# A two-layer recurrence (GRU, then a coupled oscillator): VectorE's intermediates in PSUM, its work reordered, unread products left out

## The edit

Squares (sq) go to a PSUM bank of their own; those sums that VectorE itself writes (base, pacc, praw) go to slices of a second bank, while the ones that GpSimd writes stay in SBUF. The order of VectorE's instructions changes. The two 128-column products into the unread bank before stages 2 and 3 are left out.

```diff
-        p0, praw = sb("p0", [P, W]), sb("praw", [P, W])
+        p0 = sb("p0", [P, W])
 
         t, t2 = sb("t", [P, W]), sb("t2", [P, W], f16)
         t1 = t[:, :].bitcast(mybir.dt.bfloat16)[:, 1 : 2 * W : 2]
-        sq, cub = sb("sq", [P, W]), sb("cub", [P, W])
+        cub = sb("cub", [P, W])
 
         xb, drive = sb("xb", [P, W]), sb("drive", [P, W])
 
@@ -129,17 +129,25 @@
         sp0 = {s: sb(f"sp0_{s}", [P, W]) for s in (2, 3)}
         sq0 = {s: sb(f"sq0_{s}", [P, W]) for s in (2, 3)}
 
-        base = {s: [sb(f"base{s}_{r}", [P, W]) for r in range(s + 1)] for s in (1, 2, 3)}
-
-        pacc0, pq0 = sb("pacc0", [P, W]), sb("pq0", [P, W])
-        pacc = [sb(f"pacc_{r}", [P, W]) for r in range(3)]
+        base_by_pool = {s: [sb(f"base{s}_{r}", [P, W]) for r in range(2)] for s in (2, 3)}
+
+        pacc0, pq0, pacc_by_pool = sb("pacc0", [P, W]), sb("pq0", [P, W]), sb("pacc_by_pool", [P, W])
 
 
         ps_first, ps_other = pb("ps_c_first"), pb("ps_c_other")
         ps_c = [ps_first, ps_other, ps_other, ps_other]
 
         ps_r, ps_z, ps_h, ps_i = pb("ps_r"), pb("ps_z"), pb("ps_h"), pb("ps_i")
-        ps_unread = pb("ps_unread")
+        ps_sq, ps_dve = pb("ps_sq"), pb("ps_dve")
+
+
+        kept = iter(ps_dve[:, j * W : (j + 1) * W] for j in range(8))
+        base = {1: [next(kept), next(kept)],
+                2: [b[:, :] for b in base_by_pool[2]] + [next(kept)],
+                3: [b[:, :] for b in base_by_pool[3]] + [next(kept), next(kept)]}
+        pacc = [pacc_by_pool[:, :], next(kept), next(kept)]
+        praw = next(kept)
+        sq = ps_sq[:, 0:W]
 
 
         ld_x0, ld_x, ld_coup, ld_b, ld_state, ld_fb = (sem(k) for k in (
@@ -280,17 +288,17 @@
                     pool.wait_ge(sp0_ready[s], i)
                     if first and s == 2:
                         pool.wait_ge(g0_sdrive, 1)
-                    pool.tensor_tensor(base[s][0][:, :], sp0[s][:, :], sdrive[:, :], ALU.add).then_inc(base_ready[s][0], 1)
+                    pool.tensor_tensor(base[s][0], sp0[s][:, :], sdrive[:, :], ALU.add).then_inc(base_ready[s][0], 1)
                 for s in (2, 3):
                     pool.wait_ge(base_ready[s][0], i)
                     pool.wait_ge(sq0_ready[s], i)
-                    pool.tensor_tensor(base[s][1][:, :], sq0[s][:, :], base[s][0][:, :], ALU.add).then_inc(base_ready[s][1], 1)
+                    pool.tensor_tensor(base[s][1], sq0[s][:, :], base[s][0], ALU.add).then_inc(base_ready[s][1], 1)
                 if last:
                     add_q0(i)
                     return
 
                 pool.wait_ge(pq0_ready, i)
-                pool.tensor_tensor(pacc[0][:, :], pacc0[:, :], pq0[:, :], ALU.add).then_inc(pacc_ready[0], 1)
+                pool.tensor_tensor(pacc[0], pacc0[:, :], pq0[:, :], ALU.add).then_inc(pacc_ready[0], 1)
                 if not first:
                     add_q0(i)
 
@@ -385,12 +393,6 @@
             x_part(ps_i, n_cols, 1, pick_ih)
             bias(ps_h, n_cols, pick_hh)
 
-            def fill_gap():
-
-
-                for _ in range(2):
-                    pe.matmul(ps_unread[:, 0:P], wih1[:, 0, 0:P], wih1[:, 0, 0:P], start=True, stop=True, skip_group_check=True)
-
             def coupling_hi(ps):
 
                 for half in range(HALVES):
@@ -411,8 +413,6 @@
             def body(i, before_last_gru=False, last_gru=False, last=False):
                 first = isinstance(i, int) and i == 1
                 for s in range(4):
-                    if s >= 2:
-                        fill_gap()
                     pe.wait_ge(seed_ready[s], i)
                     pe.wait_ge(t_ready[s], i)
                     coupling_hi(ps_c[s])
@@ -471,7 +471,7 @@
 
                 if s == 0:
                     act.wait_ge(q_ready[0], i)
-                act.activation(sq[:, :], q[s][:, :], ACT.Square, scale=(STEP[s] / 3) ** 0.5).then_inc(sq_ready[s], 1)
+                act.activation(sq, q[s][:, :], ACT.Square, scale=(STEP[s] / 3) ** 0.5).then_inc(sq_ready[s], 1)
 
             def shares_of_p0_and_q0(i):
 
@@ -587,7 +587,7 @@
 
                 dve.wait_ge(sq_ready[s], i)
                 dve.wait_ge(q_ready[s], i)
-                stt(cub[:, :], sq[:, :], SELF[s], q[s][:, :], ALU.subtract, ALU.mult).then_inc(cub_ready[s], 1)
+                stt(cub[:, :], sq, SELF[s], q[s][:, :], ALU.subtract, ALU.mult).then_inc(cub_ready[s], 1)
 
 
             dve.wait_ge(ld_state, 16)
@@ -639,7 +639,7 @@
             def base_term(s, r, i):
 
                 dve.wait_ge(base_ready[s][r], i)
-                return stt(base[s][r + 1][:, :], q[r][:, :], BASE_OF_Q[s][r], base[s][r][:, :]).then_inc(base_ready[s][r + 1], 1)
+                return stt(base[s][r + 1], q[r][:, :], BASE_OF_Q[s][r], base[s][r]).then_inc(base_ready[s][r + 1], 1)
 
             def advance(s, i, dst, dst_ready):
 
@@ -651,7 +651,7 @@
 
                 dve.wait_ge(q_ready[s], i)
                 dve.wait_ge(base_ready[s][s], i)
-                stt(ps_c[s][:, 0:W], q[s][:, :], -SHIFT[s] * UNIT[s], base[s][s][:, :]).then_inc(seed_ready[s], 1)
+                stt(ps_c[s][:, 0:W], q[s][:, :], -SHIFT[s] * UNIT[s], base[s][s]).then_inc(seed_ready[s], 1)
 
             def body(i, before_last_gru=False, last_gru=False, last=False):
                 first = isinstance(i, int) and i == 1
@@ -663,11 +663,13 @@
                     dve.wait_ge(sdrive1_ready, i - 1)
                 else:
                     dve.wait_ge(g0_sdrive1, 1)
-                stt(base[1][0][:, :], p0[:, :], BASE_OF_P0[1], sdrive1[:, :]).then_inc(base_ready[1][0], 1)
+                stt(base[1][0], p0[:, :], BASE_OF_P0[1], sdrive1[:, :]).then_inc(base_ready[1][0], 1)
                 if not first:
                     tanh_rest(0, i)
+                dve.wait_ge(q_ready[0], i)
+                base_term(1, 0, i)
+                if not first:
                     cube(0, i)
-                base_term(1, 0, i)
                 advance(0, i, q[1], q_ready[1])
 
 
@@ -681,49 +683,46 @@
                     dve.wait_ge(m_ready, i)
                     stt(npre[:, :], rh[:, :], 0.5, ps_i[:, 0:W]).then_inc(npre_ready, 1)
 
+                seed(1, i)
                 if not (first or last):
                     twice_r_hn()
-                seed(1, i)
+                tanh_rest(1, i)
                 if not (first or last):
                     gru_candidate()
-                tanh_rest(1, i)
                 cube(1, i)
                 base_term(2, 1, i)
+                base_term(3, 1, i)
                 if first:
                     twice_r_hn()
                     gru_candidate()
                 advance(1, i, q[2], q_ready[2])
 
-
-                base_term(3, 1, i)
                 seed(2, i)
                 base_term(3, 2, i)
                 tanh_rest(2, i)
                 cube(2, i)
                 if not last:
                     dve.wait_ge(pacc_ready[0], i)
-                    stt(pacc[1][:, :], q[1][:, :], P_OF_Q[1], pacc[0][:, :]).then_inc(pacc_ready[1], 1)
+                    stt(pacc[1], q[1][:, :], P_OF_Q[1], pacc[0]).then_inc(pacc_ready[1], 1)
+                    dve.wait_ge(pacc_ready[1], i)
+                    stt(pacc[2], q[2][:, :], P_OF_Q[2], pacc[1]).then_inc(pacc_ready[2], 1)
                 advance(2, i, q[3], q_ready[3])
 
-
-                if not last:
-                    dve.wait_ge(pacc_ready[1], i)
-                    stt(pacc[2][:, :], q[2][:, :], P_OF_Q[2], pacc[1][:, :]).then_inc(pacc_ready[2], 1)
                 seed(3, i)
                 if not last:
+                    dve.wait_ge(q_ready[3], i)
                     dve.wait_ge(pacc_ready[2], i)
-                    stt(praw[:, :], q[3][:, :], P_OF_Q[3], pacc[2][:, :]).then_inc(praw_ready, 1)
+                    stt(praw, q[3][:, :], P_OF_Q[3], pacc[2]).then_inc(praw_ready, 1)
                 tanh_rest(3, i)
-                cube(3, i)
                 if not last:
                     dve.wait_ge(praw_ready, i)
-                    clip(p0[:, :], praw[:, :]).then_inc(p0_ready, 1)
-                advance(3, i, qraw, qraw_ready)
+                    clip(p0[:, :], praw).then_inc(p0_ready, 1)
+                cube(3, i)
                 if not last:
                     dve.wait_ge(sdrive_ready, i)
                     dve.wait_ge(p0_ready, i)
-
                     seed_0().then_inc(seed_ready[0], 1)
+                advance(3, i, qraw, qraw_ready)
 
             loop(dve, body)
             dve.wait_ge(qraw_ready, T)
```

## The program it belongs to

```python
# layer 1, for each t: GRU
r = sigmoid(i_r + h_r); z = sigmoid(i_z + h_z); n = tanh(i_n + r * h_n)
h = (1.0 - z) * n + z * h
# layer 2, for each t: RK4, drive = x + h of this t
def _derivative(q, p, drive, coupling, bias):
    i_couple = jnp.tanh(q) @ coupling.T
    dq = q - q ** 3 / 3.0 - p + drive + i_couple + bias
    dp = EPSILON * (q + ALPHA - BETA * p)
    return (dq, dp)
# dq1..dq4 at q, q + DT/2*dq1, q + DT/2*dq2, q + DT*dq3
q_next = q + DT / 6.0 * (dq1 + 2 * dq2 + 2 * dq3 + dq4)   # then clipped to +-20; p alike
out = x + h + q
```

## The kernel as it stood

| | |
|---|---|
| time, median of 3 (lowest to highest) | 198.72 us (197.66 to 199.28) |
| profiled execution, span | 196.7 us |
| VectorE (DVE) busy | 170.4 us, 87% of the span, 911 instructions |
| TensorE (PE) busy | 154.6 us, 79%, 4228 products |
| ScalarE (ACT) busy | 139.7 us, 71% |
| GpSimd (POOL) busy | 128.2 us, 65% |
| mean granted clock of TensorE | 0.658 of full speed |

### One profiled run, no edit

One profiled execution on the slowest core, in us unless ns is written; L12 is line 12 of the kernel. 1 busy time (PEld: TensorE's weight loads), 2 busy tenths in 40 slices (PEclk: granted clock), 3 DMA queues, 4 the chain that ended last, 5 costly groups with the idle time before them and its releaser, 6 DMA issues.

```text
span 196.7 us, 11844 instructions
## 1 busy us (share of the span) xinstructions
PE 154.6 (79%) x4228; PEld 132.4 (67%) x4228; DVE 170.4 (87%) x911; ACT 139.7 (71%) x776; POOL 128.2 (65%) x422
## 2 busy tenths in 40 slices
PE   0189898999956999988748989998279899988752
PEld 0178787878745778877638777787268778877631
DVE  2699999999965999999938999999389999999994
ACT  5676887787754877877737777777267877787751
POOL 3847687777763677777636777776357777777650
PEclk9999669675755567678555585558555855576855
DMA  4930000000000000000000000000000000000000
GB/s 101 339 159 3 13 12 10 11 4 12 12 10 10 7 7 13 10 10 10 10 3 10 10 10 10 10 10 10 7 10 10 10 10 10 9 4 12 10 8 13
DMA packets 5958, 4.67 MB, mean 24 GB/s; under 512 B 5012, under 2 KB 5140, under 8 KB 5912
## 3 DMA queue, kind: packets, MB, share of 16 engines
q1 hardware_dynamic: 5912, 3.98, 7.0%
HBM read 2.93 MB, written 1.05 MB: 20 GB/s over the span
## 4 chain that ended last, share of the span: by engine, by line
PE 48%; DVE 32%; issue 14%; ACT 2%; DMA 2%; SPq 1%
PE ps_c_other L318 20%; DVE ps_c_other L574 8%; PE ps_c_first L318 8%; PE ps_r L318 6%; PE ps_h L318 4%; DVE cub L574 4%; DVE q L574 4%; DVE base L574 4%; PE ps_i L318 3%; DVE rh L574 3%; DVE npre L574 3%; PE ps_unread L392 2%; PE ps_z L318 2%; DVE t L584 2%; DVE pacc L574 2%
## 5 line engine op out<-in xcount | busy, mean ns | idle before, releaser
L318 PE MATMUL ps_c_other<-t,cp 128*128 128x32 bf16 (+1 forms) x1152 | 54.1, 187 | 13.7 <-DVE ps_c_other L574 11.1
L318 PEld LDWEIGHTS ps_c_other<-t,cp 128*128 128x128 f16 x1152 | 42.6, 103 | 31.4 <-DVE ps_c_other L574 26.7
L470 ACT ACTIVATE t<-q 128x64 f32<-128x64 f32 x97 | 24.8, 256 | 31.2 <-DVE q L574 31.0
L474 ACT ACTIVATE sq<-q 128x64 f32<-128x64 f32 x128 | 31.2, 244 | 4.6 <-DVE q L577 2.1
L283 POOL TENSOR_TENSOR base<-sp,sdrive 128x64 f32<-128x64 f32 x64 | 19.2, 322 | 22.0 <-ACT sp L458 22.0
L574 DVE SCALAR_TENSOR_TENSOR cub<-sq,q 128x64 f32<-128x64 f32 x128 | 31.9, 249 | 1.6
L574 DVE SCALAR_TENSOR_TENSOR base<-q,base 128x64 f32<-128x64 f32 x128 | 32.4, 253 | 0.0
L584 DVE TENSOR_TENSOR t<-t 128x64 f16<-128x64 f32 x128 | 31.6, 247 | 0.2
L574 DVE SCALAR_TENSOR_TENSOR ps_c_other<-q,base 128x64 f32<-128x64 f32 x96 | 30.3, 315 | 0.1
L318 PE MATMUL ps_c_first<-t,cp 128*128 128x32 bf16 (+1 forms) x384 | 17.6, 187 | 13.9 <-issue 11.1
L318 PE MATMUL ps_r<-xhl,wih 128*128 (+1 forms) x384 | 19.1, 189 | 9.3 <-DVE wih L574 9.3
(11 more groups left out here) (89 smaller groups left out, 428.2 us busy)
## 6 DMA issues: line engine op xcount, KB each, us to landing
out_dram<-outb SPq DMA_DIRECT2D x32, 32.0 KB, 1.5
x<-x_dram SPq DMA_DIRECT2D x1, 928.0 KB, 7.8
wih<-wih_dram SPq DMA_DIRECT2D x2, 384.0 KB, 3.4
whh<-whh_dram SPq DMA_DIRECT2D x2, 384.0 KB, 5.6
coup<-coup_dram SPq DMA_DIRECT2D x1, 256.0 KB, 6.0
x<-x_dram SPq DMA_DIRECT2D x1, 96.0 KB, 2.2
h<-cond_dram SPq DMA_DIRECT2D x1, 32.0 KB, 1.9
brow<-biases_dram SPq DMA_DIRECT2D x1, 12.0 KB
```

The source lines that it names most:

```text
L318: return pe.matmul(ps[:, half * B : (half + 1) * B], w[:, k, tile * P : (tile + 1) * P], mov, start=start, stop=True, skip_group_check=True)
L470: act.activation(t[:, :], point[:, :], ACT.Tanh).then_inc(t_ready[s], 1)
L474: act.activation(sq[:, :], q[s][:, :], ACT.Square, scale=(STEP[s] / 3) ** 0.5).then_inc(sq_ready[s], 1)
```

## A guess before measuring

The prediction took one serial recurrence, with VectorE both on the chain and full, to bound the kernel; stage savings of about 0.3 us of a 5.30 us step, over 31 steps, make 9 us: 190 us, range 185.5 to 196.5.

## Measured

The edit cost 1.7% of the run time.

The changed kernel took 201.74 us (median of 4, 201.51 to 202.52) against 198.51 us for the kernel before in the same comparison: a ratio of 1.017, 95% interval 1.013 to 1.021. It is slower, by about 3.2 us. (Both medians are of four executions.)

What follows compares the result with a forecast made beforehand.

Steps and rivals of the forecast that it cites:

- the stage from q1 to q2: Stage of 1.41 us: seed ahead of rh and npre, shorter cub and base save about 0.14, despite base_term(3,1) before advance.
- Where the slow instructions come from: VectorE instructions with two SBUF inputs are slow (seed 321 ns; rh, one in PSUM, 210), taken as GpSimd using SBUF simultaneously.
- The placement: With base, pacc, praw and sq in PSUM, five or six VectorE instructions of a step lose about 0.13 us each.
- The stage from q2 to q3: Stage of 1.39 us: rest of tanh starts about 0.25 us sooner; pacc[2] before the advance takes some 0.1 back.
- The last two stages: The last two stages of a time step give up to 0.05 us.
- The unread products: Leaving them out lowers TensorE's clock; given nothing, as 5 us hold 27 VectorE instructions at 0.98 and 28 at 0.50.
- The way to the other side: seed_0 waiting for sdrive, and pacc[2], hold advances back 0.4 us a step against 0.3 saved: 202 us; slower chance 0.06.

## Afterwards

### Why the prediction was wrong

The prediction was 190 us, faster; measured were 201.74 us, 1.7% slower than before.

**The main cause.** The reordering set base_term(3,1), a sum that reads a SBUF tile of GpSimd and a SBUF point q[1], in front of the advance that writes q[2]. There it and the sum before it (base_term(2,1), of the same kind) each begin 0.03 to 0.05 us after a GpSimd instruction has begun, take 0.36 us instead of 0.22, and hold the advance until 0.42 us after its products are done. q1 to q2 rose from 1.41 to 1.63 us. With base_term(3,1) put back behind the advance, and all else as changed, the kernel took 192.16 us, a ratio to the kernel before of 0.967 where the change had 1.017; with this move alone made in the kernel before, it took 202.29 us, a ratio of 1.017. Both parts are needed, the place and the collision: with VectorE's order as changed and only two GpSimd additions moved to a later time, both sums took 0.22 us, q1 to q2 was 1.33 us, and the kernel took 196.68 us. (Of what is left above 192.16 us, most is a new collision in the next stage, 1.38 us there.)

**What failed in the prediction.** The step that failed is its term for the stage from q1 to q2. It said that there the seed ahead of rh and npre and the shorter cube and sum "should save about 0.14, although base_term(3,1) moves in front of advance". The moved sum was given no price of its own. The same text had said that sums reading a tile of GpSimd stay slow, and then did not charge them: two of 0.36 us one behind the other, right in front of the advance. The stage lost 0.22 us instead of gaining 0.14. Of the 0.45 us by which a step missed the forecast (0.15 longer instead of 0.3 shorter), 0.36 are this stage.

**Where the slow instructions come from: right in kind, wrong in condition.** The prediction took VectorE's instructions with two SBUF inputs to be slow because GpSimd works on SBUF at the same time. It is the start that counts: an instruction beginning 0.06 us after a GpSimd start took 0.34 us, one beginning 0.18 us after it 0.22, while GpSimd was still at work. The trace of the kernel before shows it at the very place to which base_term(3,1) was moved. There GpSimd's second addition began at 113.70 us and the advance at 113.75; a sum in the advance's place begins 0.05 us behind that start, as base_term(2,1) does behind the first addition:

```profile
113.42 0.32 POOL L293 TENSOR_TENSOR pacc<-pacc,pq 128x64 f32<-128x64 f32 x1
113.47 0.36 DVE L574 SCALAR_TENSOR_TENSOR base<-q,base 128x64 f32<-128x64 f32 x1
...
113.70 0.33 POOL L269 TENSOR_TENSOR outb<-outb,q 128x64 f32 x1
113.75 0.21 DVE L574 SCALAR_TENSOR_TENSOR q<-ps_c_other,cub 128x64 f32<-128x64 f32 x1
```

**The placement: right, and undersized.** The seeds fell from 321 to 229 ns. With the placement alone, in the old order, the kernel took 189.45 us, a ratio of 0.952, which is 9.3 us off. The forecast had put all of the change at about 9, part of it for the new order. No part of the new order was seen to gain: besides base_term(3,1), the rest of it left the kernel 2.5 us above the placement alone (191.96 us with that sum back and the unread products in, against 189.45).

**The stage from q2 to q3: right in sign, too large.** Forecast was 0.25 us saved and 0.1 given back by the second pacc sum in front of the advance, 0.15 net; measured 0.06 net in the step shown (1.39 to 1.33), 0.08 by the medians of the steps. The first pacc sum met a GpSimd start (0.35 us); where base_term(3,1) had been put back it did not meet one (0.23 us) and the stage was 1.22 us.

**The last two stages: right.** They were to give up to 0.05 us; they took 1.21 and 1.29 us before, 1.19 and 1.30 after.

**The unread products: right.** Leaving them out was forecast to cost nothing, although TensorE's clock would be lower. Put back into the changed kernel they left it at 201.85 us; with base_term(3,1) also back they raised the granted clock from 0.56 to 0.76 and left the kernel at 191.96 us against 192.16. One execution of the changed kernel ran at full clock throughout and took 201.51 us, one at 0.571 took 202.52.

**The way to the other side.** The prediction also named a way to be slower: seed_0, now in front of the last advance, waits for sdrive, and this and the second pacc sum hold the advances back. The time it gave, 202 us, is the measured one, but by chance: qraw came 1.19 us after q3, no later than before, and the stage with the pacc sum was shorter than before. The loss was in a stage that the sentence did not name. Being slower by over 1% was given a chance of 6%; that was too little for a text that moved onto the chain an instruction which it had itself called slow.

### What to carry to other kernels

Before an instruction is moved in front of the one that carries the chain, write down when the other engine's instructions begin there, and price the moved one by its duration at that place, not by its duration where it was. With the 128x64 fp32 tiles of this kernel, a VectorE instruction with two SBUF inputs that begins in the first 0.19 us of a GpSimd instruction pays the rest of that time; put one input in PSUM, or let an instruction that reads PSUM stand in that slot, or shift GpSimd's start. When a change has several parts, the gain of one can hide behind the loss of another: here 9.3 us of gain were in it, and the whole came out 3.2 us slower.

### What the runs showed of the hardware

- The delay depends on the start. In the kernel before it is GpSimd's start + 0.19 us less VectorE's own start: over the 211 instructions that began within 0.15 us of one, the sum of distance and delay is 0.186 us on average and scatters by 0.008. The delay was over well before GpSimd's instruction ended, at 0.32 us. In the changed kernel a few do not fit, such as three sums that began 0.10 to 0.15 us behind the start and took 0.35; why is open.
- In the other direction GpSimd was seen to take longer as well. Its h2 subtraction takes 350 ns on average before and 308 after. The difference goes with the clip p<-praw, which reads and writes SBUF in the kernel before. In its trace the 25 subtractions that began within 0.03 us of this clip took 0.34 to 0.38 us, the four that began 0.05 to 0.06 us from it 0.308, and the clip kept its 0.18 us. In the six kernels whose clip reads PSUM, the subtraction took 304 to 309 ns throughout. The groups of GpSimd, 40 to 190 us, of before and of after:

```profile
L309 POOL TENSOR_TENSOR h<-h 128x64 f16<-128x64 f32 x26 | 9.1, 350 | 15.3 <-ACT h L458 15.3
```

```profile
L317 POOL TENSOR_TENSOR h<-h 128x64 f16<-128x64 f32 x26 | 8.0, 308 | 15.1 <-ACT h L458 15.1
```

- A clip that reads and writes SBUF met the same delay with one input: in the kernel before q<-qraw took 0.32 us on average where it began 0.04 to 0.05 us behind a GpSimd start and 0.18 to 0.20 where none had begun shortly before it. But p<-praw, which began 0 to 0.03 us behind one 14 times, was not delayed; there it was GpSimd that took longer. Which of the two pays when they start so close together was not found out.
- TensorE's granted clock did not set the time of a step at either level: 5.30 us at 0.98 and at 0.50 before, and 5.05 us at 0.56 and at 0.76 on the mean with base_term(3,1) back. Whole executions of the changed kernel took 201.51 us at 1.0 and 202.52 at 0.571.
